# The second attention's output projection as rows of tokens

**Trace summary.** The page is one execution under the profiler, slowest core; times in us unless marked ns, Lnnn a source line. Parts: engine busy times, 40 slices in busy tenths (PEclk is TensorE's granted clock), DMA queues, the critical chain, the costliest instruction groups (busy, mean ns, idle before and its releaser), DMA issues.

```text
span 260.4 us, 5810 instructions
## 1 busy us (share of the span) xinstructions
PE 243.2 (93%) x2348; PEld 173.4 (67%) x2348; DVE 156.4 (60%) x347; ACT 94.2 (36%) x208; POOL 62.7 (24%) x91
## 2 busy tenths in 40 slices
PE   8999999999999999999998999998799899999980
PEld 4776877788777869986657887887576244444440
DVE  0157879946785477687789765877623235444451
ACT  1152675534101869802758343105100122222230
POOL 8100000020001047631000001294620472222224
PEclk9999999999999999999999999999999999999998
DMA  6960000049800510029700001996244331000000
GB/s 228 370 273 0 3 5 3 3 164 430 376 2 0 196 48 0 3 56 395 306 3 3 6 3 26 383 350 132 56 122 123 85 99 35 15 14 11 15 17 12
DMA packets 10345, 28.45 MB, mean 109 GB/s; under 512 B 2300, under 2 KB 7552, under 8 KB 8656
## 3 DMA queue, kind: packets, MB, share of 16 engines
q1 hardware_dynamic: 8256, 24.48, 26.0%
q0 software_dynamic: 1056, 2.23, 3.1%
q10 hardware_dynamic: 1008, 1.38, 1.5%
HBM read 25.26 MB, written 3.28 MB: 110 GB/s over the span
## 4 chain that ended last, share of the span: by engine, by line
PE 70%; DVE 16%; ACT 5%; issue 4%; POOL 3%; POOLq 1%; DVEq 0%
PE ps L1654 11%; PE ps L1381 7%; PE ps L1580 5%; PE ps L1408 5%; PE ps L1681 4%; PE ps L1587 4%; PE ps L1233 4%; PE ps L1199 4%; PE ps L1311 3%; PE ps L1292 3%; DVE small L846 3%; DVE soft L854 2%; PE ps L1261 2%; PE ps L1280 2%; PE ps L1670 2%
## 5 line engine op out<-in xcount | busy, mean ns | idle before, releaser
L1654 PE MATMUL ps<-ex,soft 128*64 x64 | 30.4, 599 | 1.1 <-ACT soft L732 1.1
L1656 PE MATMUL ps<-ex,soft 128*64 128x512 f32 x64 | 30.4, 599 | 0.0
L1580 PE MATMUL ps<-hT,sh 128*128 128x288 f32 x64 | 16.7, 412 | 2.6 <-DVE big L1063 2.6
L1292 PE MATMUL ps<-cst,soft 128*128 128x128 f32 x128 | 17.6, 279 | 1.5 <-ACT ex L567 0.5
L1182 DVE SCALAR_TENSOR_TENSOR big<-big,ps 128x512 f32<-128x512 f32 (+1 forms) x9 | 5.6, 627 | 20.9 <-ACT big L739 20.9
L1654 PEld LDWEIGHTS ps<-ex,soft 128*64 128x64 f32 x64 | 8.0, 136 | 13.8 <-issue 13.0
L750 ACT ACTIVATE oT<-ps 128x512 f32<-128x512 f32 (+1 forms) x9 | 4.9, 550 | 32.9 <-PE ps L1670 32.7
L1292 PEld LDWEIGHTS ps<-cst,soft 128*128 128x128 f32 x128 | 13.7, 140 | 4.6 <-ACT late L582 2.6
L1311 PEld LDWEIGHTS ps<-ex,late 128*64 128x64 f32 x512 | 15.6, 138 | 1.4 <-issue 1.4
L1311 PE MATMUL ps<-ex,late 128*64 128x34 f32 x512 | 16.5, 225 | 0.0
L582 ACT ACTIVATE late<-ps 128x288 f32<-128x288 f32 x32 | 13.0, 410 | 9.2 <-PE ps L1292 8.7
(11 more groups left out here) (210 smaller groups left out, 542.7 us busy)
## 6 DMA issues: line engine op xcount, KB each, us to landing
ex<-in_experts SPq DMA_DIRECT2D x8, 1536.0 KB, 10.7
w_sb<-in_w SPq DMA_DIRECT2D x2, 1024.0 KB, 7.0
ex<-in_patches SPq DMA_DIRECT2D x6, 288.0 KB, 6.0
sh<-in_shared SPq DMA_DIRECT2D x1, 1536.0 KB, 6.9
slot_in<-late SPq DMA_DIRECT2D x8, 128.5 KB, 13.9
soft<-slot_in SPq DMA_DIRECT2D x8, 128.5 KB, 2.3
sh<-in_w_fc SPq DMA_DIRECT2D x1, 1024.0 KB, 7.4
ex<-in_w_proj SPq DMA_DIRECT2D x1, 1024.0 KB, 6.9
```

The costliest lines, as they stand in the source:

```text
L1292: last = tr(into[:, j * P:(j + 1) * P], soft[:, n % 2, 2 * t:2 * t + 2, :].rearrange("p a b -> p (a b)"), ident)
L1580: last = mm(ps[:, up_bank(i, g), 0:HALF], sh[:, at + k * INNER + m * P:at + k * INNER + (m + 1) * P], hT[:, k, cols(H)], start=(k == 0), s ...
L1654: mm(into[0:PART, :], xsT[:, s % 2, k, 0:PART], ex[:, bass.ds(expert[s] * EW + begin, INNER)], start=(k == 0), stop=(k == DC - 1))
L1656: last = mm(into[PART:SLOT, :], xsT[:, s % 2, k, PART:SLOT], ex[:, s * EW + begin:s * EW + begin + INNER], start=(k == 0), stop=(k == DC - 1))
```

**Timings so far.**

| | us |
|---|---|
| time, median of 3 runs (261.60 to 264.08) | 262.17 |
| time of the profiled execution | 262.14 |
| span of the profiled execution | 260.4 |
| TensorE products busy (PE) | 243.2 (93% of the span) |
| VectorE busy (DVE) | 156.4 (60%) |
| ScalarE busy (ACT) | 94.2 (36%) |
| GpSimd busy (POOL) | 62.7 (24%) |

**Computes.**

```python
h = _layernorm(h + _L1_attn_ref(h, L1_attn_Wqkv, L1_attn_Wout), axis=-1)
h = _layernorm(h + _L1_ffn_ref(h, ...), axis=-1)

# the end of _L1_attn_ref
out = out.transpose(0, 2, 1, 3).reshape(Bx, Tx, C)
return out @ Wout

# the begin of _L1_ffn_ref: a second normalisation, a router, experts and a shared expert
normed = _layernorm(hidden_states, ln_w, ln_b)
xf = normed.reshape(-1, h)
logits = xf @ router_w
top_idx = jnp.argmax(logits, axis=-1)
...
shared = jax.nn.silu(xf @ sh_gate) * (xf @ sh_up) @ sh_down
```

**Change tried.** The output projection of the second attention takes the attention's output as the stationary operand and `wo_sb` as the moving one, so that it yields rows of tokens (`rows_out`). The residual is added by rows from `tm`, which still holds the normalised rows of the block before; for that, the scratch of the second attention's rotation moves from `tm` to the memory of `w1_sb`. `token_major` and `residual` are no longer called for this block. Besides, `heads(n0 + 2)` stands ahead of the last `values`; the scale of the fc weights comes after the first attention's last maximum; shared gates 3 and 4 stand ahead of, and within, the chain of positions; and ScalarE copies the second slot's tokens ahead of the first slot's tanh.

```diff
-        swp = tm[:, :, :].rearrange("p a b -> p (a b)")[:, 0:4 * HALF]
+        swps = [tm[:, :, :].rearrange("p a b -> p (a b)")[:, 0:4 * HALF],
+                w1_sb[:, :, :].rearrange("p a b -> p (a b)")[:, 0:4 * HALF]]
...
             tokens_out(0)
+            tokens_out(1)
             gate_tanh(0)
-            tokens_out(1)
...
-                if layer == 0:
-                    ternary_scale(fc_nat, fc_half, fc_nhalf, fc_scale, "fc")
                 scores_max(n0 + 3)
                 scores_norm(n0 + 2)
                 if layer == 0:
+                    ternary_scale(fc_nat, fc_half, fc_nhalf, fc_scale, "fc")
                     for b in range(3):
                         fc_block(b)
...
                 else:
-                    residual(2, 0)
                     moments_twice(0)
                 scores_norm(n0 + 3)
...
                 dve.wait_ge(tm_done, 5 + H)
+                for t in range(TH):
+                    last = V.tensor_tensor(tm[0:TILE, TH * H + t, :], rows_of(2, H, t), tm[0:TILE, TH * H + t, :],
+                                           ALU.add)
+                link(last)
                 if H:
                     dve.wait_ge(rstd2_ready, H)
-                moments(lambda t: rows_of(2, H, t), 4 + H, True)
+                moments(lambda t: tm[0:TILE, TH * H + t, :], 4 + H, True)
...
-                    last = V.tensor_scalar(xn[0:TILE, TH * H + t, :], rows_of(2, H, t), mv[0:TILE, 2 * t:2 * t + 1],
+                    last = V.tensor_scalar(xn[0:TILE, TH * H + t, :], tm[0:TILE, TH * H + t, :], mv[0:TILE, 2 * t:2 * t + 1],
                                            rstd2[0:TILE, t:t + 1], ALU.subtract, ALU.mult)
...
             norm_twice(0)
-            residual(2, 1)
             experts_input(0)
             moments_twice(1)
             norm_twice(1)
...
             shared_gate(2)
+            shared_gate(3)
...
             V.tensor_tensor(posi[0:TILE, :], posf[0:TILE, :], first[0:TILE, :], ALU.add).then_inc(pos_ready, 1)
+            shared_gate(4)
...
-            for i in range(3, 2 * IC):
+            for i in range(5, 2 * IC):
                 shared_gate(i)
...
                 weights(n0 + 3)
+                heads(n0 + 2)
                 if in_last:
                     in_last()
                 values(n0 + 3)
-                heads(n0 + 2)
...
+            def rows_out(t):
+                H = t // TH
+                for k in range(DC):
+                    last = mm(ps[0:TILE, model(2, H) + t % TH // 2, (t % TH % 2) * D:(t % TH % 2) * D + D],
+                              oT[:, k, t * TILE:(t + 1) * TILE], wo_sb[:, k, :], start=(k == 0), stop=(k == DC - 1))
+                if t % TH == TH - 1:
+                    last.then_inc(tm_done, 1)
...
-                down(2, 0, wo_sb, oT, DC, lambda k: None)
+                for t in range(TH):
+                    rows_out(t)
 
-            attention(1, qkv1_sb, 2, second_half_back, first_half_out, lambda: token_major(2, 0))
+            attention(1, qkv1_sb, 2, second_half_back, first_half_out)
+            pe.wait_ge(ring_free, ring[("o", 2 * SETS - 2)] + 1)
             heads(2 * SETS - 1)
-            for s in range(2, SETS):
-                pe.wait_ge(ring_free, ring[("o", SETS + s)] + 1)
-                of = slice((s - 2) * 4 * SEQ, (s - 1) * 4 * SEQ)
-                for m in range(DC):
-                    for k in range(DC):
-                        last = mm(ps[:, model(2, 1) + m, of], wo_sb[:, k, m * P:(m + 1) * P],
-                                  oT[:, k, s * 4 * SEQ:(s + 1) * 4 * SEQ], start=(k == 0), stop=(k == DC - 1))
-                    if s == SETS - 1:
-                        last.then_inc(down_done, 1)
+            rows_out(TH)
+            pe.wait_ge(ring_free, ring[("o", 2 * SETS - 1)] + 1)
+            rows_out(TH + 1)
+            rows_out(TH + 2)
             pe.wait_ge(xn_ready, 1)
             back(2, 0, xn)
-            token_major(2, 1)
```

More of the change, by code:

```diff
@@ L808, in rope_swap @@
                 w = chunks_of(n) * HALF
-                V.stream_shuffle(swp[:, 0:w], raws[n % 2][:, 0:w],
+                V.stream_shuffle(swps[n // 2][:, 0:w], raws[n % 2][:, 0:w],
                                  [(i // HD) * HD + (i + HD // 2) % HD for i in range(32)]).then_inc(swapped, 1)
@@ L815, in rope_sin @@
                 a = chunks_of(n) * 8
-                s4 = swp[:, 0:a * SEQ].rearrange("p (a t) -> p a t", t=SEQ)
+                s4 = swps[n // 2][:, 0:a * SEQ].rearrange("p (a t) -> p a t", t=SEQ)
                 V.tensor_tensor(s4, s4, const("sin").unsqueeze(1).to_broadcast([P, a, SEQ]),
@@ L826, in rope_add @@
             def rope_add(n):
-                raw = raws[n % 2]
+                raw, swp = raws[n % 2], swps[n // 2]
                 dve.wait_ge(sin_done, n + 1)
```

**After the run.** The edit saved 0.65% of the run time.

The kernel after takes 261.07 us (median of 16 runs, 260.31 to 262.70), the kernel before 262.24 us in the same comparison: a ratio of 0.9935, 95% interval 0.9913 to 0.9957, or 1.7 us less. That ratio is the one of the means (261.01 and 262.72 us); the medians lie 1.2 us apart. The profiled execution took 260.89 us, with a span of 259.1 us against 260.4.

A forecast was written before the change was run, and what follows sets the result against it. The prediction took TensorE to set the pace, nearly without a break, leaving only its waits to win. Its sum, 1.9 - 2.55 - 1.06 - 0.48 = -2.2 us, led from 262.17 to about 259.9 us, range 258.2 to 261.6.

The forecast's parts named there:

- The wait for a gate, 2.55 us, closes.: Shared expert: with gates 3 and 4 pulled ahead of the chain of positions, TensorE should find them done, saving 2.55 us.
- The second slot's tokens, 1.06 us.: Expert loop: ScalarE copies these tokens before the tanh instead of after it, closing a TensorE wait of 1.06 us.
- The scores' maximum no longer waits, 0.48 us.: First attention: the maximum no longer stands behind the weight scale's long reduction, worth 0.48 us ahead of the first up products.
- The router of the second half comes 1.9 us late.: After the second attention: matmuls and adds delay the second half's router by about 1.9 us, shared products covering a part.
- The adds: VectorE, second attention: three of about 0.48 us, 1.44 us a half, replace two residual adds of 0.95 us together.
- 0.8 for the products: Second attention's output: the matmuls put the first half's expert input about 0.8 us later.
- The transposes' 0.86 us make TensorE nearly even.: Second attention's output: products cost 2.6 us a half instead of 2.1; six transposes of 0.86 us go away.
- The way to the other side: Shared expert: gate 3 delays the positions by 0.9 us while the 2.55 us wait stays, giving 263.4 us.

**Why the prediction was right, and what it missed.**

The prediction was 259.9 us, 2.2 us less than before (its own sum gives 260.0: 262.17 - 2.19 is 259.98); measured were 261.07 us, 1.2 us less by the medians and 1.7 us by the ratio of the means. The main cause of the outcome is the reordering and not the new projection: the three reorderings alone took 258.09 us, 4 us less than the kernel before (262 us with a full clock), and the projection by rows without them took 264.50 us in its one execution with a full clock, 2.5 us more. Together they give the measured time almost as a plain sum, -4 + 2.5. The forecast had -4.1 for the reorderings and +1.9 for the rows: its mechanism was right, and it fell short mainly in what the rows and the heads moved with them cost.

- **"The wait for a gate, 2.55 us, closes."** Right. TensorE had waited 2.55 us for a gate that VectorE did behind the chain of positions; after the change 0.28 us of it are left, and the shared expert's down products, which follow, moved from 2.09 us late to 0.18 us early. With the gates alone put back, the wait of 2.6 us returned and the kernel took 264.07 us (262.6 to 263.3 at the fullest clock).
- **"The second slot's tokens, 1.06 us."** Right. With the copy alone put back behind the tanh, the wait of 1.1 us returned and the kernel took 262.25 us, 1.2 us more: nothing behind the wait takes it up, as TensorE has only 0.1 us of idle time before the slots' gate and up products when the wait is closed.
- **"The scores' maximum no longer waits, 0.48 us."** The wait went, but half of the gain was given back 9 us later. The prediction overlooked that the heads moved ahead of the last values are in a function that both attentions use. From the first up products to their second group it took 8.82 us instead of 8.56; with the heads put back it was 8.60. This reordering was not run by itself; the trace alone shows its size.
- **"The router of the second half comes 1.9 us late."** Right in size, 2.09 us on the clock of the trace, 1.98 of them counted from the start of the output product; incomplete in its parts. The adds were given 1.44 us a half and took 1.07. With the adds left out altogether, the second half's router came 0.9 us sooner. The other 1.1 us arise ahead of the first half's router, where the prediction had 0.8 for the products: products of 2.75 us instead of 2.13, and a wait ahead of the last heads of 1.01 us instead of 0.57. That second term was not in the prediction. Before, TensorE had other heads to transpose while VectorE divided the last set; moved ahead, they left it nothing to do. With them put back the wait fell to 0.43 us and the first half's router came 0.7 us sooner, still 0.35 us later than before the change. So 0.9 us belong to the adds, 0.7 to the moved heads, and about 0.35 to the longer products less the transposes.
- **"The transposes' 0.86 us make TensorE nearly even."** True of its busy time, 243.9 us against 243.2, and of no use for the end: in each half the products take 0.62 us more, and where transposes of 0.86 us stood ahead of the router TensorE now waits 0.91 us for the expert input.
- **The way to the other side**, a gate that delays the positions while the long wait stays, came only in part. The early gate did hold the positions up: it ended at 182.00 on VectorE, and their chain began at 181.98, though TensorE had been through with the counts by about 181.5. Of those 0.5 us at most 0.28 reached TensorE: it had the next shared products to do, and the 0.28 us that it still waited were for the next gate, which stands behind that chain and ended at 185.61, just ahead of TensorE's 185.75.

By the traces the parts are +1.98 us from the output product to the second half's router, -2.27 in the shared expert, +0.21 ahead of the first slots (not forecast, cause open), -1.28 in them, and -0.26 in the attentions ahead of the output product: together -1.62 us, where the forecast had +1.9, -2.55, -1.06 and -0.48. In the profiled executions +0.37 us at the embedding, which the change does not touch, stands against it.

**What to carry to other kernels.**

A change that comes as a bundle is best judged part by part: here the part that gives it its name, with the moved heads, costs 2.5 us, and the reorderings beside it bring 4. To leave out transposes pays only where TensorE's time for them is on the path and what replaces them is not longer; here a residual that had run by features came back as adds ahead of the moments. And a filler moved ahead of a wait is no longer there to fill it.

**What the runs showed of the hardware.**

**Behind waits of a microsecond or less TensorE's clock fell to half, in some executions and not in others.** With the heads put back, the profiled execution took 5.82 us for the shared expert's first sixteen product passes, which took 4.13 us in the kernel before and after. Stretches of that execution, where the number ahead of the last two is the granted TensorE clock as a share of full speed:

```profile
168.00:170.00 2.00, 2.00 (x7) 1.46 (x6) 1.42 (x9) 0.41 (x1) 0.73 (x1) 0.65 1.00 424
170.00:172.00 2.00, 2.00 (x6) 1.43 (x5) 1.78 (x4) 0.00 (x0) 1.92 (x4) 0.50 1.02 406
```

The same stretch of the kernel after:

```profile
170.00:172.00 2.00, 2.00 (x10) 1.55 (x9) 1.23 (x8) 0.47 (x2) 1.44 (x2) 1.00 1.07 455
```

The clock fell to 0.50, the lower of its two levels (1.2 GHz), with TensorE busy throughout, just after waits of 0.43 and 0.91 us within 6 us; the sixteen passes took 1.7 us longer. With the second slot's tokens put back the same passes took 5.82 us as well, but only 0.8 us of that arrived at the down products, 36.11 us behind the output product's start instead of 35.27: the waits of 0.27 and 0.22 us that the kernel after has behind these passes fell away. With the rows alone the clock fell behind the wait of 0.91 us and again by the end of that of 2.55 us (24 passes in 7.75 us instead of 6.06), while the profiled execution before kept a clock of 1.00 through its own wait of 2.55 us. Behind the same waits of 1.01 and 0.91 us it fell with the gates put back and with the tokens put back, and stayed at full speed in the kernel after and with the adds left out. What decides between the two was not settled; the four executions of the reorderings alone, where TensorE waits less, lay within 0.3 us of each other.

**The same operation from SBUF was faster than from PSUM, until GpSimd worked beside it.** The normalisation of one tile took 530 to 540 ns before, from PSUM. In both lines the durations are in ns, shortest, median, longest; first before, then after, from SBUF:

```profile
L986 DVE TENSOR_SCALAR late<-ps,small x6: 530/532/540, 162.6 to 170.2; 96x256 f32<-96x256 f32 x6
```

```profile
L989 DVE TENSOR_SCALAR late<-tm,small x6: 398/403/903, 163.1 to 172.2; 96x256 f32<-96x256 f32 x6
```

Five took about 400 ns; the one of 903 ns started when GpSimd began a product of two SBUF tiles at 172.19. It lies on the path: TensorE waited 0.27 us for its result. It is no single event: in all five traces in which the operation reads SBUF, exactly one of the six took 899 to 903 ns, each time the one beside the start of that GpSimd product. In the three traces in which it reads PSUM none took more than 540 ns, beside the same product; with the adds left out, the kernel after but for the adds and the source of moments and normalisation, the six took 529 to 539 ns. The Trainium skill, "VectorE: DVE Perf Modes", section "Mode 2×_2P — use both read ports for one tensor", says that such an operation with one SBUF tensor reads through two ports, and that PSUM cannot serve it so; the trace agrees with the direction, 403 against 532 ns. The Trainium skill, "SBUF — State Buffer", section "Who interferes with whom", says that this mode and GpSimd exclude each other on a shared pair of ports; the long operation in each of the five traces is in line with it, though no run took the GpSimd product away.
